# Clearing a scatter buffer from another queue and in four pieces, with more row slots and an early residual, in a two-layer decoder

## The chip, the cores and the metric

One core of one Trainium2 chip runs the whole program. The metric is the time on the device in microseconds (us). Five engines work side by side and meet at semaphores: TensorE (PE) multiplies and transposes, VectorE (DVE) and ScalarE (ACT) do the arithmetic around it, GpSimd (POOL) does some of that and issues the indirect transfers, and SyncE (SP) issues most of the plain transfers. SP, ACT and POOL each have a queue of transfers of their own, and 16 DMA engines carry them out.

## The reference, cut to what matters

Four sequences of 256 tokens, 256 channels, float32, pass two decoder layers. Each part is followed by an addition of its input (the residual) and a layer normalisation.

```
layer 0: attention with a triangular solve (16 heads of 16)
         four gated experts on a context, chosen by token id
         mixture of 16 experts, 4 per token:
           logits = x @ router_weight.T + router_bias;  top 4, softmax -> score
           out = sum_e score[t, e] * (((up + 1) * glu) @ down_proj[e] + down_proj_bias[e])
layer 1: retention (4 heads of 64), a recurrence over the tokens, 32 small experts per sequence
```

## The kernel before

The program is six stages, one after the other, each a block that all engines enter and leave together: attention, the four experts by token, the mixture of 16 experts ("router stage"), retention, recurrence, and the mixed experts. Leaving a block takes a drain of every engine. A batch is one of the four sequences.

The mixture is done sparsely through a buffer in HBM, `rows_x`, of 18432 rows of 273 words: 256 channels, the number of the token that the row belongs to, and 16 scores. In the second stage every token is scattered by POOL into four rows of it, one per chosen expert (32 indirect transfers, eight per batch, L1173). Each expert's rows fill whole blocks of 128 rows; rows that no token takes must be blank and point to a waste row. So the kernel writes `rows_x` full with a constant row (`blank`) first, and zeroes two HBM arrays `sums` of 1152 rows of 256. These three transfers, 19656 KB and twice 1152 KB, are issued at the very start by ACT (L397, L400), ahead of its first copies. Their semaphore `cleared` is waited for only by POOL ahead of the first scatter. The first ACT instructions (L403, L404) wait for ten transfers of constants and weights that SP issues at the start; PE's first transposes (L702) need the result of L404.

Attention runs batch by batch. Late in each batch's preparation, in `invert`, SP issues two small transfers inside SBUF, `left_t<-nm_t` (24 KB each, L389); PE waits for them in the numerators (L777). The next transfers on SP's queue are the batch's residual input `x_res` (L378) and the next-but-one batch's input `x_in` (L383).

In the second stage, for batch b, PE transposes the normalised output of batch b-1, multiplies the gated hidden values by the second weights for four experts e, and after e = 1 computes the router's logits of batch b-1 (L1203) from `xt`, which ACT copies at L903. DVE then selects the top four (`select`), adds the residual for batch b (L1152), and computes the slots (`locate`).

The router stage goes over 47 blocks j of 128 rows. SP loads block j from `rows_x` into one of `XS` = 6 slots `xb` (L1321); from j = 6 on a load waits until the add of block j-6 has landed. PE transposes it (L1434) two iterations ahead of its use, computes the bias product and gate and up projections (L1442, L1444), transposes the hidden values (L1453), and multiplies down (L1461) two iterations later. ACT scales the result by the row's score into `y` (L1350), and POOL adds it to `sums[j % 2]` at the rows' token numbers by an indirect adding transfer (L1423), each waiting for the one before it on the same array. With j = 6 SP also issues nine loads for the retention stage. After the loop, PE transposes the scores (L1486), ACT copies them (L1364), PE multiplies them by the down-projection biases (L1493), DVE adds the residual `xn` into `base` (L1393), SP loads both `sums` back in eight transfers (L1328), and DVE adds both to `base` (L1400, L1401), normalises all four batches together (statistics L1403, aggregates L1406, L1408, a power on POOL L1425, scaling L1413), and PE transposes (L1499) for ACT's copies to `xt` (L1367).

Of the kernel before, what the change touches and what calls it, by code (L numbers as in the profile page):

```python
# [15 lines left out]
F32 = mybir.dt.float32  # L16
# [5 lines left out]
P = 128  # L22
NB, T, C = 4, 256, 256
TB = T // P
# [9 lines left out]
WIDE = C + 17  # L34
NEG = -1.0e30
# [92 lines left out]
def build(nc, io, consts, out, debug=None):  # L128
    with ExitStack() as ctx:
# [18 lines left out]
        g["sums"] = [nc.dram_tensor(f"sums_{s}", (NB * T + P, C), F32, kind="Internal").ap() for s in range(2)]  # L148
# [51 lines left out]
def layer0_attention_in(nc, io, consts, bank, g, sb, sem, dram):  # L200
# [90 lines left out]
    with nc.Block() as block:  # L291
# [102 lines left out]
        def _(act):  # L394
            act.dma_start(blank[:], consts["blank"]).then_inc(blank_in, 16)
            act.wait_ge(blank_in, 16)
            act.dma_start(g["rows_x"].rearrange("(a p) c -> p a c", p=P),  # L397
                          blank[:].rearrange("p (a c) -> p a c", a=1).broadcast_to([P, ROWS // P, WIDE])).then_inc(g["cleared"], 16)
            for s in range(2):
                act.dma_start(g["sums"][s].rearrange("(a p) c -> p a c", p=P),  # L400
                              blank[:, 0:C].rearrange("p (a c) -> p a c", a=1).broadcast_to([P, NB * TB + 1, C])).then_inc(g["cleared"], 16)
# [465 lines left out]
class Norm:  # L867
# [5 lines left out]
    def __init__(self, nc, g, sb, out_bank, before, links_before=None):  # L873
        self.nc, self.bank = nc, out_bank
        self.xn, self.xt, self.ident, self.neg_half, self.passed = (g[n] for n in ("xn", "xt", "ident", "neg_half", "passed"))
        self.y, self.ys = sb("y", [P, TB, C]), sb("ys", [P, TB, C])
        self.stats, self.mv, self.rstd = sb("stats", [P, TB, 6]), sb("mv", [P, TB, 2]), sb("rstd", [P, TB])
# [64 lines left out]
def layer0_experts_by_token_in(nc, io, bank, g, sb, sem, dram):  # L942
# [37 lines left out]
    with nc.Block() as block:  # L980
# [184 lines left out]
        def _(pool):  # L1165
            def scatter(b):
                pool.wait_ge(slot_s, b + 1)
                pool.wait_ge(row_s, b + 1)
                if b == 0:
                    pool.wait_ge(g["cleared"], 16 * 3)  # L1170
# [11 lines left out]
        def _(pe):  # L1182
# [34 lines left out]
            for b in range(NB):  # L1217
# [10 lines left out]
                for e in range(E):  # L1228
                    pe.wait_ge(hid_s, b * E + e + 1)
# [6 lines left out]
                    if b and e == 1:  # L1236
                        logit(b - 1)
# [42 lines left out]
def layer0_experts_by_router_in(nc, io, consts, bank, g, sb, sem, dram):  # L1280
# [5 lines left out]
    XS, YS = 6, 4  # L1286
# [10 lines left out]
    y = sb("yw", [P, YS, C])  # L1297
    ones3 = cast[0:3, P:2 * P]
    score_t = sb("score_t", [E, NT * P])
    base, part0, part1 = (gu_flat[:, NB * T * 2 * i:NB * T * 2 * (i + 1)].rearrange("p (b t c) -> p b t c", b=NB, t=TB) for i in range(3))  # L1300
# [790 lines left out]
```

## Time and profile before

| | |
|---|---|
| median of 3 runs | 1133.92 us (1131.31 to 1135.7) |
| the profiled execution's own time | 1133.19 us |
| its span, first to last instruction | 1131.4 us |
| attention, experts by token | 0 to 526, to 628.4 us |
| router stage | 628.4 to 863.5 us |
| retention, recurrence, mixed experts | to 968, to 1063, to 1131.4 us |
| busy over the span: PE, DVE, ACT, POOL | 743.2, 612.1, 307.6, 182.4 us |
| mean granted TensorE clock | 0.766 of full speed |

The stages follow each other, so each has a limit of its own, and the shares over the span say little. A time in the profile counts from the first instruction; an instruction's row has its start, its length, and in brackets how long its engine had been idle before it and what ended that.

### The profile page before, as it was taken

How to read it: one execution, taken by the hardware profiler on the slowest of the kernel's cores; microseconds unless marked ns; L12 is line 12 of the kernel's file. 1: busy time of each engine (PE TensorE's matmuls, PEld its weight loads, DVE VectorE, ACT ScalarE, POOL GpSimd, SP SyncE). 2: the span in 40 equal slices, each digit the busy share in tenths (PEclk: the TensorE clock that was granted, in tenths of full speed). 3: DMA queues.
4: the chain of work that ended last, by engine and by line, in shares of the span. 5: the costliest groups of instructions: out<-in, count | busy, mean ns of one | idle time of the engine just before them, and what ended most of it. 6: DMA issues, size and time to landing. Idle time of an engine off the chain costs nothing. (4 is left out here: it accounts for less than half of the span.)

```text
span 1131.4 us, 16325 instructions
## 1 busy us (share of the span) xinstructions
PE 743.2 (66%) x5441; PEld 539.2 (48%) x5441; DVE 612.1 (54%) x1695; ACT 307.6 (27%) x723; POOL 182.4 (16%) x153
## 2 busy tenths in 40 slices
PE   0025659967996898894993669999985675011186
PEld 0014347756765787783882234444444454000075
DVE  1006897695778778413686122222234786788523
ACT  0016367126703831401231112222322111001100
POOL 0002020020002000000046123333330010122200
PEclk9997676568666856755996789999986987555588
DMA  9990000000000000003922153443444000000001
GB/s 296 310 291 1 21 1 1 1 3 21 2 1 3 11 2 3 11 2 112 400 69 93 52 129 63 68 68 63 68 88 153 29 1 0 0 0 0 1 0 38
DMA packets 62080, 70.09 MB, mean 62 GB/s; under 512 B 5552, under 2 KB 56224, under 8 KB 62000
## 3 DMA queue, kind: packets, MB, share of 16 engines
q1 hardware_dynamic: 32768, 35.78, 9.7%
q10 hardware_dynamic: 20928, 22.63, 7.1%
q0 software_dynamic: 8304, 10.64, 5.8%
q8 instruction: 47, 0.77, 0.3%
q14 instruction: 33, 0.27, 0.1%
HBM read 34.62 MB, written 34.17 MB: 61 GB/s over the span
## 5 line engine op out<-in xcount | busy, mean ns | idle before, releaser
L1382 DVE TENSOR_SCALAR l0f_uc<-ps 128x256 f32<-128x256 f32 x47 | 20.0, 425 | 150.5 <-PE ps L1444 150.5
L1444 PE MATMUL ps<-l0f_wgu,l0f_xbt 128*128 x188 | 96.3, 636 | 0.0
L1423 POOL DMA_INDIRECT sums<-l0f_yw,l0f_xb x47 | 72.8, 1550 | 142.9 <-ACT l0f_yw L1350 98.9
L670 POOL COPY l0a_right<-l0a_left 128x512 bf16<-128x512 bf16 x24 | 24.1, 1049 | 295.4 <-DVE l0a_left L519 295.4
L805 PE MATMUL ps<-l0a_u,l0a_e_t 32*32 32x16 f32 (+2 forms) x768 | 69.7, 209 | 1.9 <-ACT l0a_u L456 1.7
L612 DVE TENSOR_TENSOR l0a_invt<-l0a_inv,l0a_low 128x110 f32<-128x110 f32 (+35 forms) x244 | 67.0, 316 | 2.1
L801 PE MATMUL ps<-l0a_u,l0a_e_t 128*32 128x16 f32 x512 | 57.1, 216 | 6.4 <-ACT l0a_u L456 6.3
L805 PEld LDWEIGHTS ps<-l0a_u,l0a_e_t 32*32 32x32 f32 (+2 forms) x768 | 54.5, 141 | 9.3 <-issue 4.7
L542 DVE TENSOR_REDUCE l0a_rowmax<-ps 128x2 f32<-128x512 f32 x64 | 44.2, 690 | 24.2 <-PE ps L748 23.6
L702 PE MATMUL ps<-ident,l0a_x_in 128*128 128x128 f32 x16 | 4.4, 429 | 77.1 <-ACT l0a_identb L404 77.1
L448 ACT ACTIVATE l0a_e_nat<-ps,l0a_negmax 128x256 f32<-128x256 f32 (+1 forms) x128 | 51.8, 452 | 10.9 <-DVE l0a_negmax L548 10.8
L745 PE MATMUL ps<-l0a_masks,l0a_identb 128*128 128x256 bf16 x128 | 47.7, 373 | 10.2 <-ACT l0a_e_nat L448 8.8
L819 PE MATMUL ps<-l0a_rhs,l0a_inv_t 32*32 32x16 f32 x896 | 50.8, 206 | 5.2 <-DVE l0a_rhs L565 5.1
L609 DVE TENSOR_TENSOR l0a_inv<-l0a_inv,l0a_invt 128x110 f32<-128x110 f32 (+35 forms) x244 | 53.1, 259 | 0.1
L468 ACT ACTIVATE l0a_e_t<-ps 128x768 f32<-128x768 f32 x64 | 47.3, 831 | 21.4 <-PE ps L780 21.2
L819 PEld LDWEIGHTS ps<-l0a_rhs,l0a_inv_t 32*32 32x32 f32 x896 | 47.8, 146 | 10.5 <-issue 10.0
L777 PE MATMUL ps<-l0a_masks,l0a_identb 128*128 128x256 bf16 x128 | 39.3, 307 | 16.5 <-DMA l0a_left_t<-l0a_nm_t 8.5
L1461 PE MATMUL ps<-l0f_wd,l0f_hidt 128*128 x188 | 50.0, 390 | 0.0
L1444 PEld LDWEIGHTS ps<-l0f_wgu,l0f_xbt 128*128 128x128 f32 x188 | 32.8, 194 | 34.7 <-issue 34.7
L456 ACT COPY l0a_u<-ps 32x128 f32<-32x128 f32 x64 | 15.7, 256 | 123.6 <-PE ps L819 123.4
L500 DVE TENSOR_TENSOR l0a_beta<-ps,l0a_bb 128x16 f32<-128x16 f32 x8 | 1.4, 175 | 87.9 <-PE ps L711 87.5
L801 PEld LDWEIGHTS ps<-l0a_u,l0a_e_t 128*32 128x32 f32 x512 | 42.5, 145 | 13.2 <-issue 8.7
(362 smaller groups left out, 1714.5 us busy)
## 6 DMA issues: line engine op xcount, KB each, us to landing
rows_x<-blank ACTq DMA_DIRECT2D x1, 19656.0 KB, 73.5
l0f_wgu<-in_L_ffn_gate_up_proj SPq DMA_DIRECT2D x8, 1024.0 KB, 10.9
l0f_xb<-rows_x SPq DMA_DIRECT2D x47, 136.5 KB, 2.1
l0f_wd<-in_L_ffn_down_proj SPq DMA_DIRECT2D x8, 512.0 KB, 11.2
sums<-blank ACTq DMA_DIRECT2D x2, 1152.0 KB, 44.8
l0f_wgu<-sums SPq DMA_DIRECT2D x8, 256.0 KB, 4.3
l1m_wv<-in_L_ffn_w_v SPq DMA_DIRECT2D x1, 2048.0 KB, 9.7
l1m_wo<-in_L_ffn_o_weights SPq DMA_DIRECT2D x1, 2048.0 KB, 15.1
```

The lines of the kernel that those rows point to most:

```text
L448: ex = nc.scalar.activation(e_nat[:, h, lo:hi], sc[:, lo:hi], ACT.Exp, scale=0.25, bias=negmax[:, s, h:h + 1], accum_out=den[:, s, h:h + 1])
L468: nc.scalar.activation(e_t[:, k, 2 * p:2 * p + 2, :], src, ACT.Exp, scale=0.25).then_inc(e_t_s, 1)
L542: nc.vector.tensor_reduce(rowmax[:, 0, k, 2 * p:2 * p + 2], sc[:, :, 0:2 * P], AX, ALU.max)
L609: ins = nc.vector.tensor_tensor(part, part, tmp, ALU.add)
L612: ins = nc.vector.tensor_tensor(tmp, inv[:, 0:k, j:j + 1].broadcast_to([P, k, hi - lo]), col, ALU.mult)
L745: nc.tensor.matmul(dst[:, P:3 * P], identb[:], masks[:, k, :], start=True, stop=False, skip_group_check=True)
L801: mm = nc.tensor.matmul(dst, e_t[:, 0, h, P + Q * q:P + Q * q + Q], u1[:, 0, h, 0:D], start=True, stop=(q == 0), tile_position=(0, Q * q))
L805: mm = nc.tensor.matmul(dst, e_t[0:Q * q, 0, h, lo:lo + Q], u1[0:Q * q, t, h, 0:D], start=(t == 0), stop=True, tile_position=(0, Q * q))
L819: mm = nc.tensor.matmul(bank(SOLVE_BANK[gr])[rows, i * D:i * D + D], inv_t[rows, 1 - t, h, :], src, start=True, stop=True, tile_position=( ...
L1423: pool.indirect_dma_start(g["sums"][j % 2], at, y[:, j % YS, :], None, compute_op=ALU.add).then_inc(added[j % 2], 16)
L1444: mm = nc.tensor.matmul(bank(j % 2), xbt[:, j % 2, k, :], gu_flat[:, bass.ds(e * (4 * F) + k * 2 * F, 2 * F)], start=False, stop=(k == CC ...
L1461: mm = nc.tensor.matmul(bank(6 + j % 2)[:, 0:C], hidt[:, j % 2, k, :], wd_flat[:, bass.ds(e * (2 * C) + k * C, C)], start=(k == 0), stop=( ...
```

## The change

- The constant row is loaded by SP. ACT no longer issues any clearing transfer. In `invert`, for each batch, behind the two `left_t` transfers, SP now issues a quarter of `rows_x` (4608 rows) and a quarter of each `sums` (288 rows from 96 partitions): twelve transfers in place of three. POOL waits for all twelve ahead of the first scatter.
- In the second stage the logits of batch b-1 are computed ahead of the wait for e = 1 rather than behind its products.
- In the router stage there are ten slots of rows (`XS` = 10) on five semaphores (`XI` = 5); a load also waits for the load five before it. The nine retention loads move with `XS` from j = 6 to j = 10.
- The score transposes, ACT's copy and the bias products move from behind the loop to ahead of PE's first row transposes. DVE adds the residual to the products in place, in `xn`, ahead of its loop. SP waits for it behind the load of block 1, then stores `xn` (1024 KB) over the zeroes in `sums[0]`; POOL's first add waits for that store. PE's first two `turn_hidden` and `down` wait until the banks are free of bias products.
- At the end `base` and its adds are gone: per batch DVE adds the two loaded sums, takes statistics, and hands POOL a power of two columns; it scales batch b-1 behind the measures of batch b.

```diff
+            sp.dma_start(blank[:], consts["blank"]).then_inc(blank_in, 16)
...
                     sp.dma_start(left_t[96:99, k, :, :], nm_t[48 * k:48 * k + 48, :]).then_inc(nm_rows, 16)
+                if type(i) is int and i == 0:
+                    sp.wait_ge(blank_in, 16)
+                sp.dma_start(g["rows_x"][bass.ds(i * (ROWS // NB), ROWS // NB), :].rearrange("(a p) c -> p a c", p=P),
+                             blank[:].rearrange("p (a c) -> p a c", a=1).broadcast_to([P, ROWS // NB // P, WIDE])).then_inc(g["cleared"], 16)
+                for s in range(2):
+                    sp.dma_start(g["sums"][s][bass.ds(i * (SUMS // NB), SUMS // NB), :].rearrange("(a p) c -> p a c", p=96),
+                                 blank[0:96, 0:C].rearrange("p (a c) -> p a c", a=1).broadcast_to([96, SUMS // NB // 96, C])).then_inc(g["cleared"], 16)
...
-            act.dma_start(blank[:], consts["blank"]).then_inc(blank_in, 16)
-            act.wait_ge(blank_in, 16)
-            act.dma_start(g["rows_x"].rearrange("(a p) c -> p a c", p=P),
-                          blank[:].rearrange("p (a c) -> p a c", a=1).broadcast_to([P, ROWS // P, WIDE])).then_inc(g["cleared"], 16)
-            for s in range(2):
-                act.dma_start(g["sums"][s].rearrange("(a p) c -> p a c", p=P), ...).then_inc(g["cleared"], 16)
...
                 for e in range(E):
+                    if b and e == 1:
+                        logit(b - 1)
                     pe.wait_ge(hid_s, b * E + e + 1)
...
-                    if b and e == 1:
-                        logit(b - 1)
...
-    XS, YS = 6, 4
+    XS, XI, YS = 10, 5, 4
...
-                sp.dma_start(xb[:, j % XS, :], g["rows_x"][bass.ds(at, P), :]).then_inc(x_in[j % XS], 16)
+                if j >= XI:
+                    sp.wait_ge(x_in[j % XI], 16 * (j // XI))
+                sp.dma_start(xb[:, j % XS, :], g["rows_x"][bass.ds(at, P), :]).then_inc(x_in[j % XI], 16)
+                if j == 1:
+                    sp.wait_ge(base_s, NB)
+                    sp.wait_ge(g["cleared"], 16 * 3 * NB)
+                    sp.dma_start(g["sums"][0][0:NB * T].rearrange("(n p) c -> p n c", p=P), xn[:].rearrange("p b t c -> p (b t) c")).then_inc(stored, 16)
...
             pe.wait_ge(w_in, 16 * (E + 1))
+            for t in range(NT):
+                mm = nc.tensor.transpose(bank(0, 2)[0:E, t * P:t * P + P], row[:, t, C + 1:C + 1 + E], ident[:])
+            mm.then_inc(st_psum, 1)
+            pe.wait_ge(st_s, 1)
+            for b in range(NB):
+                for t in (2 * b, 2 * b + 1):
+                    mm = nc.tensor.matmul(bank(4 + b)[:, t % 2 * C:t % 2 * C + C], score_t[:, t * P:t * P + P], bd[:], start=True, stop=True)
+                mm.then_inc(st_psum, 1)
...
+            for b in range(NB):
+                tiles = slice(TB * b, TB * b + TB)
+                dve.wait_ge(part_in[b], 32)
+                link(nc.vector.tensor_tensor(y[:, tiles], part1[:, b], part0[:, b], ALU.add))
+                for n in range(TB * b, TB * b + TB):
+                    st = nc.vector.bn_stats(stats[:, n], y[:, n])
+                link(st)
+                for n in range(TB * b, TB * b + TB):
+                    ag = nc.vector.bn_aggr(mv[:, n], stats[:, n])
+                link(ag)
+                nc.vector.tensor_scalar(rstd[:, tiles], mv[:, tiles, 1], LN_EPS, None, ALU.add).then_inc(norm.var_s, 1)
+                if b:
+                    scale(b - 1)
+            scale(NB - 1)
```

## Rows read from the trace of the kernel before

**Rows 1.** Timeline from the start: start, length (us), engine, line, operation [idle before].
```profile
4.30 66.02 ACTq L400 DMA_DIRECT2D sums<-blank  x1
...
7.19 0.84 SPq L373 DMA_DIRECT2D l0a_bb<-in_L_attn_bb  x1
...
74.46 1.28 ACT L403 ACT_TABLE_LOAD   x1 [74.46 <-issue]
75.75 1.04 ACT L403 CAST l0a_masks<-l0a_e_nat 128x1024 bf16<-128x1024 f32 x1
...
77.09 1.08 PE L702 MATMUL ps<-ident,l0a_x_in 128*128 128x128 f32 x4 [77.09 <-ACT l0a_identb L404]
```

**Rows 2.** Issues of transfers: KB each, median us from issue to landing.
```profile
sums<-blank ACTq DMA_DIRECT2D x1, 1152.0 KB, 75.9
...
l0a_bb<-in_L_attn_bb SPq DMA_DIRECT2D x1, 8.0 KB, 8.2
...
l0f_xb<-rows_x SPq DMA_DIRECT2D x47, 136.5 KB, 2.1
```

**Rows 3.** One stretch of the start: busy by engine, PEclk, DMA share, GB/s.
```profile
5.00:10.00 5.00, 0.00 (x0) 0.00 (x0) 0.62 (x3) 0.00 (x0) 0.00 (x0) 1.00 0.97 320
```

**Rows 4.** Timeline, attention and its third input's transposes.
```profile
129.24 1.72 SPq L389 DMA_DIRECT2D l0a_left_t<-l0a_nm_t  x2
...
L702 PE MATMUL ps<-ident,l0a_x_in x4: 421/421/474, 208.6 to 209.3; 128*128 128x128 f32 x4
```

**Rows 5.** Waits, 250 to 275 us: us in total, times, longest.
```profile
PE ps L777 <- DMA l0a_left_t<-l0a_nm_t: 2.8, 1, 2.8
```

**Rows 6.** Timeline of the second stage, batch 3.
```profile
593.85 0.57 ACT L903 COPY xt<-ps 128x512 f32<-128x512 f32 x1
...
596.46 3.70 PE L1232 MATMUL ps<-ct,l0x_hid 128*128 128x256 f32 x16
```

**Rows 7.** The second stage's end and the router stage's start.
```profile
L980 POOLq DRAIN  x1: 14005/14005/14005, 614.2 to 614.2; - x1
...
631.64 0.66 PE L1434 MATMUL ps<-ident,l0f_xb 128*128 128x128 f32 x2 [19.68 <-DMA l0f_xb<-rows_x]
...
634.26 1.28 ACT L1342 ACT_TABLE_LOAD   x1
...
641.37 0.39 PE L1442 MATMUL ps<-l0f_bias,l0f_cast 3*128 x1
```

**Rows 8.** Timeline of the block loop: two early blocks, then three late rows.
```profile
670.21 1.03 PE L1461 MATMUL ps<-l0f_wd,l0f_hidt 128*128 x4
...
673.74 1.03 PE L1461 MATMUL ps<-l0f_wd,l0f_hidt 128*128 x4
...
820.33 1.55 POOL L1423 DMA_INDIRECT sums<-l0f_yw,l0f_xb  x1 [2.71 <-ACT l0f_yw L1350]
...
826.29 0.44 PE L1434 MATMUL ps<-ident,l0f_xb 128*128 128x128 f32 x2 [0.34 <-DMA l0f_xb<-rows_x]
...
830.97 0.39 PE L1442 MATMUL ps<-l0f_bias,l0f_cast 3*128 x1
```

**Rows 9.** Timeline: the bias products behind the loop.
```profile
836.76 1.04 PE L1486 MATMUL ps<-ident,l0f_row 128*16 128x128 f32 x8
...
838.88 6.20 PE L1493 MATMUL ps<-l0f_bd,l0f_score_t 16*128 16x256 f32 x16 [1.09 <-ACT l0f_score_t L1364]
```

**Rows 10.** The stretch of those products: busy by engine, PEclk, DMA share, GB/s.
```profile
838.88:845.10 6.22, 6.20 (x16) 4.43 (x16) 1.29 (x2) 0.00 (x0) 1.55 (x1) 0.58 0.51 78
```

**Rows 11.** The end of the router stage: timeline, and the drain (ns).
```profile
846.62 0.69 DVE L1400 TENSOR_TENSOR l0f_wgu<-l0f_wgu 128x512 f32<-128x512 f32 x1 [0.21 <-DMA l0f_wgu<-sums]
...
858.20 2.67 DVE L1413 TENSOR_SCALAR xn<-l0f_wgu,l0f_norm_mv,l0f_norm_rstd 128x256 f32<-128x256 f32 x8 [1.86 <-POOL l0f_norm_rstd L1425]
...
862.70 0.59 ACT L1367 COPY xt<-ps 128x512 f32<-128x512 f32 x1 [0.27 <-PE ps L1499]
...
L1312 POOLq DRAIN  x1: 5611/5611/5611, 856.5 to 856.5; - x1
```

More of the change, by code:

```diff
@@ L34 @@
 WIDE = C + 17
+SUMS = NB * T + P
 NEG = -1.0e30
@@ L147, in build @@
         g["rows_x"] = nc.dram_tensor("rows_x", (ROWS, WIDE), F32, kind="Internal").ap()
-        g["sums"] = [nc.dram_tensor(f"sums_{s}", (NB * T + P, C), F32, kind="Internal").ap() for s in range(2)]
+        g["sums"] = [nc.dram_tensor(f"sums_{s}", (SUMS, C), F32, kind="Internal").ap() for s in range(2)]
         g["blank"] = sb("blank", [P, WIDE])
@@ L1296, in layer0_experts_by_router_in @@
     hidt = sb("hidt", [P, 2, CC, P])
-    y = sb("yw", [P, YS, C])
+    y = sb("yw", [P, NT, C])
     ones3 = cast[0:3, P:2 * P]
     score_t = sb("score_t", [E, NT * P])
-    base, part0, part1 = (gu_flat[:, NB * T * 2 * i:NB * T * 2 * (i + 1)].rearrange("p (b t c) -> p b t c", b=NB, t=TB) for i in range(3))
+    part0, part1 = (gu_flat[:, NB * T * 2 * i:NB * T * 2 * (i + 1)].rearrange("p (b t c) -> p b t c", b=NB, t=TB) for i in range(2))
     part = (part0, part1)
-    norm = Norm(nc, g, sb, bank(6), 2)
+    norm = Norm(nc, g, sb, bank(6), 2, buffers=False)
     stats, mv, rstd = sb("norm_stats", [P, NT, 6]), sb("norm_mv", [P, NT, 2]), sb("norm_rstd", [P, NT])
-    x_in = [sem(f"x_in_{n}") for n in range(XS)]
+    x_in = [sem(f"x_in_{n}") for n in range(XI)]
     added = [sem(f"added_{n}") for n in range(2)]
@@ L1348, in weigh @@
                     act.wait_ge(added[j % 2], 16 * ((j - YS) // 2 + 1))
-                act.wait_ge(x_in[j % XS], 16 * (j // XS + 1))
+                act.wait_ge(x_in[j % XI], 16 * (j // XI + 1))
                 nc.scalar.activation(y[:, j % YS], bank(6 + j % 2)[:, 0:C], ACT.Copy,
                                      scale=xb[:, j % XS, bass.ds(e + (C + 1), 1)]).then_inc(y_s, 1)
+            act.wait_ge(st_psum, 1)
+            nc.scalar.copy(score_t[:], bank(0, 2)[0:E, :]).then_inc(st_s, 1)
             for j in range(2):
@@ L1362, in _ @@
                 weigh(j)
-            act.wait_ge(st_psum, 1)
-            nc.scalar.copy(score_t[:], bank(0, 2)[0:E, :]).then_inc(st_s, 1)
             for b in range(NB):
@@ L1404, in _, with scale @@
-            link(st)
-            for n in range(NT):
-                ag = nc.vector.bn_aggr(mv[:, n], stats[:, n])
-            link(ag)
-            nc.vector.tensor_scalar(rstd[:], mv[:, :, 1], LN_EPS, None, ALU.add).then_inc(norm.var_s, NB)
-            dve.wait_ge(norm.rstd_s, norm.before + NB)
-            for b in range(NB):
+            link = Link(dve, link_s, 3 * NB, 0)
+            def scale(b):
+                dve.wait_ge(norm.rstd_s, norm.before + b + 1)
                 for t in range(TB):
@@ L1421, in _ @@
                     pool.wait_ge(added[j % 2], 16 * (j // 2))
+                elif j == 0:
+                    pool.wait_ge(stored, 16)
                 at = bass.IndirectOffsetOnAxis(ap=xb[:, j % XS, C:C + 1].bitcast(I32), axis=0)
                 pool.indirect_dma_start(g["sums"][j % 2], at, y[:, j % YS, :], None, compute_op=ALU.add).then_inc(added[j % 2], 16)
-            pool.wait_ge(norm.var_s, norm.before + NB)
-            nc.gpsimd.tensor_tensor(rstd[:], rstd[:], neg_half[:, 0:NT], ALU.pow).then_inc(norm.rstd_s, NB)
+            for b in range(NB):
+                pool.wait_ge(norm.var_s, norm.before + b + 1)
+                tiles = slice(TB * b, TB * b + TB)
+                nc.gpsimd.tensor_tensor(rstd[:, tiles], rstd[:, tiles], neg_half[:, 0:TB], ALU.pow).then_inc(norm.rstd_s, 1)
         @block.tensor
@@ L1429, in turn @@
             def turn(j):
-                pe.wait_ge(x_in[j % XS], 16 * (j // XS + 1))
+                pe.wait_ge(x_in[j % XI], 16 * (j // XI + 1))
                 if j >= 2:
@@ L1481, in _ @@
                 down(j, es[j])
-            pe.wait_ge(gs_s, BLOCKS)
-            pe.wait_ge(uc_s, BLOCKS)
-            for t in range(NT):
-                mm = nc.tensor.transpose(bank(0, 2)[0:E, t * P:t * P + P], row[:, t, C + 1:C + 1 + E], ident[:])
-            mm.then_inc(st_psum, 1)
-            pe.wait_ge(st_s, 1)
-            pe.wait_ge(xt_s, BLOCKS)
-            pe.wait_ge(ht_s, BLOCKS)
-            for h in range(2):
-                for t in range(4 * h, 4 * h + 4):
-                    mm = nc.tensor.matmul(bank(2 + t // 2)[:, t % 2 * C:t % 2 * C + C], score_t[:, t * P:t * P + P], bd[:], start=True, stop=True)
-                mm.then_inc(st_psum, 1)
             for b in range(NB):
```

40 lines of the change are left out of this document (17 added, 23 removed).

## The prediction

> **What bounds the kernel now.** The stages run one after another, so I read each for the wait that ends last in it. First the timeline from the start: for 77 us nothing computes. ACT's issue of its second clearing transfer lasts 66.02 us, a third follows, and only at 74.46 us does ACT reach its first work; its cast and PE's first transposes at 77.09 follow at once [rows 1]. What the cast waits for otherwise had been there long: the last of the ten constant loads was issued at 7.19 and landed 8.2 us later, at 15.4 [rows 1, 2]. So some 60 us at the start are ACT standing in its own issue behind a full queue, not data that is missing.
>
> Then the timeline of the block loop. Between two early blocks, which are not short of rows, the same instruction recurs after 673.74 - 670.21 = 3.53 us [rows 8], PE without a gap. Over the whole loop it is slower: from block 2's bias product at 641.37 to block 46's at 830.97 are 44 steps in 189.6 us, 4.31 each [rows 7, 8]. A late block shows why: an add issued at 820.33 is followed by transposes of new rows at 826.29, which PE had waited for [rows 8]. These 5.96 us are the add's landing (about 3.8), and the load that waited for the slot (2.1 from issue to landing [rows 2]). With six slots, a block's rows are needed two iterations ahead of it and its slot comes free only after the add of the block six before: of six steps, four are taken by that lead and by the down product two iterations late, two are left for down product, scaling, add and load. About 8.3 us in two steps is 4.15 each. Slots bound the loop, not PE.
>
> Last, the tail: DVE starts on the loaded sums at 846.62, scales at 858.20 after 1.86 us of waiting for POOL, and ACT's last copy ends at 863.3 [rows 11].
>
> **The start.** ACT's three issues go. The cast then waits for the constants alone. SP's loads there are about 2.5 MB, now 2.6 with the blank row. At 320 GB/s, as the engines moved in the stretch from 5 to 10 us [rows 3], that is 8.2 us from the first data at about 3 us, plus a microsecond of landing: all there at about 12 us. The bounds: the last issue (now 7.7) plus the shortest landing of such a transfer, 2.1 [rows 2], is 9.8; and as late as before plus one more issue is 15.9, plus 1.28 if the table load should wait with the cast [rows 1]. In the router stage a table load of ACT stands at 634.26, long ahead of the input of the activation that wants it [rows 7], so I take it as hidden. The cast moves from 75.75 to 12: **63.7 us less**, bounds 58.5 and 66.
>
> **The clearing, moved.** A piece is (19656 + 2 x 1152) / 4 = 5490 KB, 5.6 MB. Before, 21.3 MB took 75.9 us [rows 2], 281 GB/s, so a piece takes 20 us; three issues a batch are now on SP's queue, and SP will stand in the second or third for most of it. Behind SP in batch 0 are x_res and x_in. The latter is wanted at 208.6, 79 us after 129.24 [rows 4]; 20 us plus 3 of landing fits. The later batches have the same order with about a hundred microseconds between. Cost 0. If that cover were gone, each batch would pay up to 20 us. What is critical is `left_t`, ahead of the piece: PE waits 2.8 us for it in a batch [rows 5]. I take no delay, because it is issued first; as bounds, 0 and one more such wait for each of four batches, 11 us. POOL's wait for all twelve comes 100 us after the last piece.
>
> The Trainium skill, DMA: Bandwidth & Descriptors, section Queues, rings and completion order, says that a ring takes descriptors in order and that a completion waits only for earlier writes of that engine. By it transfers behind `left_t` cannot hold its completion, the same sum. No row of this trace shows two such transfers in that order.
>
> **The logits.** In batch 3 `xt` is ready at 593.85 + 0.57 = 594.42, while e = 0 ends about half of 3.70 us ahead of the logits, near 594.0 [rows 6]. So PE would wait 0.4 us and finish e = 3 at about 600.5 rather than 600.16, while DVE gets the logits some 1.2 us sooner and has its selection done about when the sums come. The adding of y starts where the later of the two ends; both move by less than a microsecond in opposite directions. I take 0, bounds -1 and +1 over three batches.
>
> **The router stage's start.** The previous stage ends with POOL's drain, 614.2 + 14.0 = 628.2 [rows 7]. PE then has the score transposes and the bias products ahead of the rows. Eight transposes took 1.04 us at full clock [rows 9], 2.1 at half; 1.09 us of waiting for ACT's copy; 6.20 us of products at a granted clock of 0.58, so mostly at the lower of its two levels, 1.2 GHz [rows 9, 10]. From 628.5: 638.0. PE's first row transposes were at 631.64 [rows 7], so these are 6.4 late. Part comes back: block 0 ran at the low clock before, and now follows nine microseconds of PE work. Then SP: DVE's last add at 638.8, the store of 1.05 MB at 281 GB/s is 3.7 us plus issue and landing, and the rows of block 2 queue behind it: there at 644.5 (bounds 642 from a load alone, 648 if the store runs at half rate). PE transposes block 2 then, and block 1's step of 2.7 us leads to block 2's bias product at 647.7 instead of 641.37: **6.3 us more**, bounds 3 and 10.
>
> The Trainium skill, TensorE: Matmul & The Clock Gate, Part 4, says transposes by PE do not count as activity that releases the clock. By it the products alone would start the rise, as they do in row and sum here; if the rise came during them, the sum would be about 1 us less.
>
> **The loop.** Ten slots leave six steps, not two, for the 8.3 us: 1.4 us a step. The adds on one array follow each other by about 4 us, 2 a block; POOL's issue is 1.55 [rows 8]. So PE's 3.53 is next. From block 2: 43 steps of 3.53 and one of 3.3 (no row transposes in the last) are 155.1, block 46 at 802.8 against 830.97, so 28.2 less, with the late start counted. The retention loads now go when SP has load 10 out, near 657; SP is through them at 665, and load 11, wanted at about 676, lands by 671. The stall they made is gone too. **28.2 us less**, bounds 24.5 and 31.5.
>
> **The tail.** It begins 15.7 us behind block 46's bias product, as before. The score transposes and products leave it, but the loads hid these. Four adds of 0.69 go [rows 11]. DVE's work from the first add to the end of scaling is 14.25 us, less 1.86 of waiting, less 2.9 of adds, plus some 1.5 of extra semaphore steps: 11, so scaling ends at 857.6 in the old time, and one batch's transposes and copy at 859.5. But POOL's drain lasted 3.9 us beyond its 1.67 us power [rows 11]; behind the fourth power at about 856.3 it ends at 861. Against 863.5: **2.5 us less**, bounds 1 and 4.
>
> **The sum.** 63.7 + 28.2 + 2.5 = 94.4. The profiled execution took 1133.19 us, 1.8 more than its span of 1131.4, and stands 0.7 under the median of 1133.92. 1133.2 - 94.4 = 1038.8; for `left_t` I add 1: **1040**.
>
> **The rivals.**
> *The ten slots do nothing and the loop keeps its old step* (adds or clock bound it). For: every POOL issue was close behind both y and an earlier landing. Against: 3.53 with adds running [rows 8]. With 4.15 a step, 44 steps cost 27 us more: 1067. Chance 0.10.
> *Constants come late, or attention is slowed by the pieces beside it* (instruction loads and small transfers share the engines): +5 to +20, 1045 to 1060; for it speaks the 8.2 us landing of 8 KB beside the clearing [rows 2]. Chance 0.13 for over 1050.
> *The left rows are held until the piece behind them is written.* Four times 20 us: 1120. Against it is the order of issue. Chance 0.03. *It ends slower than before* if also a piece takes over 24 us, since four such holds eat 94 us; at 40 us, half the rate, it gives 1200. Chance 0.02.
>
> The forecast with 1040 has 0.70; 0.02 is left for something much better. The range 1027 to 1062 takes in the bounds of the terms and the milder rival. A difference of under 0.5% can't be told from no change here. Faster by over 0.5%: 0.97, within: 0.01, slower: 0.02.
>
> **What would show it.** In the profile after: PE's first transposes near 13 us; an SP issue of a clearing transfer lasting over 10 us in each batch, with PE's wait for `left_t` still about 3 us; block 2's bias product about 6 us later after the drain than before; a step of 3.53 us from there on with no wait of PE for rows; POOL's drain ending the router stage. I'd be wrong if attention from PE's first transposes took longer than before (449 us), if PE still waited for rows, or if its clock fell below full in the loop.

## The result and the profile after

The changed kernel took 1045.81 us (median of 10 runs, 1042.84 to 1048.27), against 1135.46 us for ten runs of the kernel before beside it: a ratio of 0.9206, 95% interval 0.9177 to 0.9235. The forecast was 1040, the range 1027 to 1062. The profiled execution took 1042.77 us, its span is 1041.0, so 90.4 us less than before. Executions come in two states, and one of the first kernel with seven slots, 1094.6 us, was in the slower one and is left out of its total below.

The stages, from PE's first instruction and then from barrier to barrier:

| us | before | after | difference | forecast |
|---|---|---|---|---|
| until PE's first instruction | 77.1 | 14.9 | -62.2 | -63.7 |
| attention | 449.0 | 452.3 | +3.3 | +1 |
| experts by token | 102.3 | 102.7 | +0.4 | 0 |
| router stage | 235.1 | 206.5 | -28.6 | -30.7 |
| retention | 104.6 | 101.8 | -2.8 | 0 |
| recurrence, mixed experts | 163.2 | 162.7 | -0.5 | 0 |

The start, in the timeline of after (start, length, engine, line, operation, idle time before it and what ended it), answers to [rows 1]:

```profile
0.73 1.28 ACT L405 ACT_TABLE_LOAD   x1 [0.73 <-PEq L2095]
...
6.16 0.52 SPq L375 DMA_DIRECT2D l0a_bb<-in_L_attn_bb  x1
13.59 1.04 ACT L405 CAST l0a_masks<-l0a_e_nat 128x1024 bf16<-128x1024 f32 x1 [11.57 <-DMA l0a_bb<-in_L_attn_bb]
...
14.93 1.09 PE L704 MATMUL ps<-ident,l0a_x_in 128*128 128x128 f32 x4 [14.93 <-ACT l0a_identb L406]
```

ACT has its table at 2.0 us and then waits only for the last constant, 13.59 - 6.16 = 7.4 us behind that load's issue. No issue of 66 us stands in front of it. In the twelve later profiles, whose start is the same but for one that issues the whole clearing there, PE's first instruction came between 12.64 and 15.56 us.

In batch 0 of attention, SP's queue now reads so (compare [rows 4]; `sums<-blank` is two issues in one row):

```profile
68.60 1.73 SPq L391 DMA_DIRECT2D l0a_left_t<-l0a_nm_t  x2
70.37 0.43 SPq L394 DMA_DIRECT2D rows_x<-blank  x1
70.86 11.98 SPq L397 DMA_DIRECT2D sums<-blank  x2
83.21 0.87 SPq L380 DMA_DIRECT2D l0a_x_res<-in_x  x1
```

The issues of transfers (KB each, median us to landing) answer to [rows 2]:

```profile
rows_x<-blank SPq DMA_DIRECT2D x4, 4914.0 KB, 18.7
...
sums<-xn SPq DMA_DIRECT2D x1, 1024.0 KB, 4.8
```

SP stands 12 us behind its own piece, in each batch. The piece's own issue takes 0.43 us; it is the next issue on the queue that stands, 10.6 us for the first of the two sums here. Nobody wants what SP issues after that: `x_res` goes out at 84 and is first used at 202.

The router stage's start, PE and SP, answers to [rows 7]; the stage begins at 569.9:

```profile
570.04 1.87 PE L1488 MATMUL ps<-ident,l0f_row 128*16 128x128 f32 x8 [16.52 <-PEq L983]
...
573.00 7.19 PE L1493 MATMUL ps<-l0f_bd,l0f_score_t 16*128 16x256 f32 x16 [1.09 <-ACT l0f_score_t L1363]
...
580.12 1.11 PE L1451 MATMUL ps<-ident,l0f_xb 128*128 128x128 f32 x4
...
580.95 0.40 SPq L1330 DMA_DIRECT2D sums<-xn  x1
...
586.20 0.44 PE L1451 MATMUL ps<-ident,l0f_xb 128*128 128x128 f32 x2 [0.64 <-DMA l0f_xb<-rows_x]
...
589.64 0.38 PE L1459 MATMUL ps<-l0f_bias,l0f_cast 3*128 x1
```

From block 2's bias product, the last row, to block 46's at 744.89 are 155.2 us, against 189.6 [rows 7, 8]; every one of the 43 steps from block 2 to block 45 is 3.53 or 3.54 us. The 0.64 us at 586.20 is PE's only wait for rows in the stage.

The tail, answering to [rows 11]: block 46's bias product, then the sums, the last scaling, the last copy, and the drain in ns:

```profile
744.89 0.39 PE L1459 MATMUL ps<-l0f_bias,l0f_cast 3*128 x1
...
760.86 0.69 DVE L1417 TENSOR_TENSOR l0f_yw<-l0f_wgu 128x512 f32<-128x512 f32 x1 [11.31 <-DMA l0f_wgu<-sums]
...
764.41 0.69 DVE L1417 TENSOR_TENSOR l0f_yw<-l0f_wgu 128x512 f32<-128x512 f32 x1 [1.58 <-DMA l0f_wgu<-sums]
...
772.30 0.74 DVE L1411 TENSOR_SCALAR xn<-l0f_yw,l0f_norm_mv,l0f_norm_rstd 128x256 f32<-128x256 f32 x2 [0.26 <-POOL l0f_norm_rstd L1442]
...
774.24 0.59 ACT L1376 COPY xt<-ps 128x512 f32<-128x512 f32 x1 [0.41 <-PE ps L1516]
```

```profile
L1315 POOLq DRAIN  x1: 4732/4732/4732, 771.4 to 771.4; - x1
```

ACT is done at 774.8, and the drain ends at 776.1: the drain ends the stage.

### The profile page after: what moved, and what is told of

It reads as the page before. It is cut to its first block and busy times, and to the rows that moved or that the text cites. A ratio compares the mean times of both kernels' runs of the same rounds, so it can differ in the third digit from the quotient of the medians.

```text
span 1041.0 us, 16346 instructions
## 1 busy us (share of the span) xinstructions
PE 734.5 (71%) x5441; PEld 540.6 (52%) x5441; DVE 610.7 (59%) x1694; ACT 305.2 (29%) x723; POOL 183.8 (18%) x156
## 5 line engine op out<-in xcount | busy, mean ns | idle before, releaser
L458 ACT COPY l0a_u<-ps 32x128 f32<-32x128 f32 x64 | 15.7, 256 | 123.7 <-PE ps L821 123.4
L779 PE MATMUL ps<-l0a_masks,l0a_identb 128*128 128x256 bf16 x128 | 39.8, 311 | 16.4 <-DMA l0a_left_t<-l0a_nm_t 8.7
L748 PE MATMUL ps<-l0a_right_t,l0a_left_t 96*128 96x256 bf16 x128 | 48.4, 378 | 0.0
L1351 ACT ACTIVATE l0f_gs<-ps 128x256 f32<-128x256 f32 x47 | 18.1, 384 | 100.0 <-DVE l0f_uc L1396 100.0
```

Of the source, the lines that this page charges most:

```text
L748: nc.tensor.matmul(dst[:, 0:2 * P], left_t[0:96, k, h, P:T], right_t[0:96, h, :], start=False, stop=True, skip_group_check=True)
```

## The experiments

Twelve runs were made, of ten new kernels, one of them twice, and of after again. Their ratios are to the kernel before on the same chip and in the same call; the stage times come from their profiles. The questions were three: is the start's gain due to the queue or to the pieces; are ten slots what frees the loop; and what do the moved products and the attention stage's 3 us cost.

**The clearing alone.** The kernel before, with the pieces on SP and nothing else of the change (the first two hunks of the diff).

> The kernel before with only the clearing moved to SP's queue in four pieces. Theory: the gain at the start is ACT's stand in its own issue and nothing else of the change adds to it. PE's first transposes at 15 us instead of 77, attention from there 449 to 453 us, the router stage 235 us as before: about 1075 us, 60 less than before. Rival: the pieces beside attention take part of it back, 10 us or more: 1085 or above.

Measured: 1078.0 us, ratio 0.9434 (0.9407 to 0.9462). PE's first instruction at 13.90, attention 454.2, router stage 241.5, block 2 to block 46 in 195.8 us. The start is the clearing's alone. Attention is 1 us above the 449 to 453 expected and the router stage 6 us above its 235. The loop keeps its slow step. That it takes 195.8 us, against 189.6 in the profile before, is not due to the pieces: the next kernel has the old router stage and no pieces, and its loop takes 194.9. Beside these two the kernel before took 1142.31 and 1139.07 us, and 1135.46 beside after; whether the chip is the cause stays open.

**The queue without the pieces.** The kernel before, with its three whole transfers issued by SP behind the last constant.

```diff
             sp.dma_start(bb[:], ...).then_inc(consts_in, 16)
+            sp.wait_ge(blank_in, 16)
+            sp.dma_start(g["rows_x"]...whole...).then_inc(g["cleared"], 16)
+            for s in range(2):
+                sp.dma_start(g["sums"][s]...whole...).then_inc(g["cleared"], 16)
```

> The kernel before with nothing changed but the queue of the clearing: the same three whole transfers (20 MB) issued by SP behind the last constant instead of by ScalarE ahead of its cast. It tells the queue from the pieces. My theory: the 62 us at the start come from ScalarE no longer standing behind the transfers, and any queue that no early work needs gives them: TensorE's first instruction at 14 us as in after. What pieces add is that SP is free: here SP stands until about 75 us, so batch 1's x_in, wanted at about 66 us, lands near 80, and VectorE waits: attention longer than with pieces by 10 to 16 us, total 1087 to 1093 against 1078 with pieces. The rival (the 20 MB themselves slow the first batch, wherever they are issued, through the constants' transfers or the instruction supply): TensorE starts at over 20 us, or the first batch lasts over 60 us instead of 53. The other rival (nothing in batch 0 or 1 waits for SP): total 1078, pieces were not needed.

Measured: 1102.01 us, ratio 0.9667 (0.9637 to 0.9697). The queue of SP and the first instruction behind it:

```profile
7.28 74.35 SPq L381 DMA_DIRECT2D sums<-blank  x2
81.67 3.29 SPq L392 DMA_DIRECT2D l0a_x_in<-in_x  x1
85.00 1.72 SPq L398 DMA_DIRECT2D l0a_left_t<-l0a_nm_t  x2
...
91.18 1.09 PE L704 MATMUL ps<-ident,l0a_x_in 128*128 128x128 f32 x4 [22.71 <-DMA l0a_x_in<-in_x]
```

TensorE starts at 15.56, where kernels with pieces start at 12.64 to 15.09: the start's gain is ACT's freedom, whatever the size of a piece. But attention takes 475.3 us, 21 more than with pieces, where I had expected 10 to 16, and the total lies above the 1087 to 1093 expected. I had counted only batch 1's input. The left rows of batch 0 stand on the same queue as well, issued at 85.00 instead of about 67 to 69, and the input late besides: from PE's first instruction to those left rows 69.4 us instead of 53.4, and 127.6 instead of 122.6 from there to the next. That is over the 60 us that I had named as a sign of the rival, a first batch slowed by the 20 MB themselves. Up to these rows it was not slowed: ACT had written `nm_t`, from which the left rows are taken, at 68.87, 53.3 us behind PE's first instruction, and 53.6 in after. Then the rows waited 16 us for SP. So moving the transfers gives the start, and cutting them or placing them keeps it.

**Slots of rows.** After with `XS` = 6, and with seven, in two forms. The first form with seven kept the line `sp.wait_ge(added[j % 2], ...)`: with an odd number of slots that is the other array than the one to which the slot's last block was added, so odd blocks still waited for the add of block j - 6, and even ones only for that of block j - 8. It doesn't test seven slots. The second form mends that:

```diff
-    XS, XI, YS = 10, 5, 4
+    XS, XI, YS = 7, 5, 4
...
-                    sp.wait_ge(added[j % 2], 16 * ((j - XS) // 2 + 1))
+                    sp.wait_ge(added[(j - XS) % 2], 16 * ((j - XS) // 2 + 1))
```

> The changed kernel with six slots of rows again. Theory: the slots alone set the step of the block loop: it goes back from 3.53 to about 4.13 us, with the stop at the retention loads, and block 2 to block 46 take about 190 us again instead of 155: about 1080 us. Rival: the loop owes its step to something else in the change (the first add's store, the bias products out of the way): under 1060 us.

> The changed kernel with seven slots. Theory: a slot is bound for four steps plus 8.3 us, so seven slots leave three steps for 8.3 us, 2.8 each, less than PE's 3.53: the full step of 3.53 from the first added slot. Only the nine retention loads, now behind load 7, make block 8 late by about 5.5 us: about 1051 us. Rival: the gain grows with each slot, a quarter of it for the first of four: about 1071 us.

> After with seven slots of rows instead of ten, and with the load's wait looking at the array to which the slot's last block was really added, so that loads run seven blocks ahead for odd and even blocks alike. My theory (one slot more than six already breaks the ring of load, compute, add, load; more slots only cover the late loads behind retention's 17 transfers): block steps of 3.53 us, and one longer step of 5 to 6 us more near block 7 to 9, so 155 + 5.5 = 161 us from block 2 to block 46, total about 1051. The rival (the ring is longer than seven steps of 3.53 us, and ten are needed): steps of over 3.7 us throughout, over 165 us from block 2 to block 46, total over 1056. If the run with six slots was slow for another reason than the slots: near 195 us, total 1083.

| | block 2 to 46 | router stage | total | ratio |
|---|---|---|---|---|
| six slots | 194.7 us | 244.6 | 1082.83 | 0.9474 (0.9448 to 0.95) |
| seven, first form | 198.7 | 249.7 | 1083.66 | 0.946 (0.9415 to 0.9505) |
| seven, mended | 163.6 | 213.3 | 1050.71 | 0.9235 (0.9184 to 0.9287) |
| ten (after) | 155.2 | 206.5 | 1045.81 | 0.9206 (0.9177 to 0.9235) |

PE's waits for rows from 570 to 780 us (us in all, times, longest), with six slots and with seven, mended. The six-slot kernel's stage lasts until 818.6, and over all of it the waits are 27.7 us in 27:

```profile
PE ps L1451 <- DMA l0f_xb<-rows_x: 26.2, 26, 7.8
```

```profile
PE ps L1451 <- DMA l0f_xb<-rows_x: 6.2, 2, 5.8
```

With seven the one long wait stands behind the retention loads. SP issues those from 596.94 to 603.03, then the next block's rows, and PE has stood by then:

```profile
603.87 33.73 SPq L1326 DMA_DIRECT2D l0f_xb<-rows_x  x9
```

```profile
610.53 0.69 PE L1451 MATMUL ps<-ident,l0f_xb 128*128 128x128 f32 x2 [5.75 <-DMA l0f_xb<-rows_x]
...
612.86 0.60 PE L1459 MATMUL ps<-l0f_bias,l0f_cast 3*128 x1
```

That step took 10.6 us and the next 4.8, so 8.4 in all where I had expected 5.5: PE had waited 5.75, and came back at the low clock (the bias product takes 0.60 us here, 0.39 a moment before). All other steps are 3.53. So the slow step is gone with the seventh slot, and the three beyond it buy only cover for the retention loads. These 8.4 us are read from the loops; the ratios of seven and ten slots overlap. What eight or nine would do wasn't tried. The run with six slots has all the other edits and is no faster than the clearing alone (0.9474 against 0.9434, its router stage 3.1 us longer): without slots the early products only cost. With slots they are no gain either, as far as the profiles show: they stand for the 6.7 us by which block 2 is later behind the barrier, and the stage's tail is 1.0 us shorter. No run has ten slots with the products left behind the loop, so what the change would take without this edit was not measured.

**The logits.** After, with `logit(b - 1)` back behind the matmuls of e = 1.

> After with the logits' matmuls of the experts by token back at their old place, behind expert 1's second matmuls instead of ahead of them: the one moved edit that the prediction put at 0 (within 1 us either way). My theory: by-token stage 102.7 us within 0.5, total as after within 0.2%. The rival (the earlier logits let the last select and rank start earlier, or delay the experts): that stage longer or shorter by over 1 us.

Measured: 1046.6 us, ratio 0.917 (0.9132 to 0.9209), the by-token stage 102.3 us against 102.7 and 103.1 in two profiles of after. The edit is worth nothing that can be told.

**The products moved further.** After, with the score transposes, the copy, the products, the adds and the store behind the last `rank` of the by-token stage, under POOL's drain of 14 us:

```diff
             rank(NB - 1)
+            pe.wait_ge(slot_s, NB)
+            ... eight score transposes, wait for ACT's copy, eight bias products ...
...
             tabulate()
+            for b in range(NB): ... xn[:, b] = bank(2 + b) + xn[:, b] ...
```

> The changed kernel with the score transposes, ACT's copy, the bias products, DVE's four adds and the store into the first sum moved into the stage before, behind the last ranking, where PE idles 16.5 us until POOL has issued its scatters and drained. Theory: these cost 6.8 us on the path at the router stage's start and are hidden there: block 2's bias product 13 us after the drain instead of 19.7, about 1039 us. Rival: block 2's rows are what is late anyway, or the store delays the scatters: 1044 to 1048 us.

Measured: 1038.58 us, ratio 0.9088 (0.9066 to 0.9109). Block 2's bias product came 12.7 us behind the barrier instead of 19.7, the router stage took 198.4. But the drain was longer, 16.4 us, and the by-token stage took 105.1. To tell the store from chance, and to compare it on one chip with after, three kernels ran together: after, this one again, and one in which only the store stays in the router stage.

> The changed kernel itself, unaltered, on the same chip as the two that follow, so that they can be compared with it: near 0.92 of the kernel before.

> The kernel of the earlier run bias_stage2 again, beside after on one chip. My theory (block 2 starts 6 us earlier after the barrier, by-token stage 2 us longer because the store runs beside the last scatters and the drain waits for both): 3.5 to 6 us below after, ratio about 0.4% to 0.5% lower. The rival (what the first run showed beyond that was the clock's phase): no more than 2 us below after.

> As bias_stage2_again, but the store of the residual stays in the router stage, issued behind the loads of blocks 0 and 1 as in after; only the score transposes, the copy, the bias products and the adds run behind the last rank of the by-token stage. My theory (the store lengthened the drain there): by-token stage 103 us instead of 105.2, block 2 still 12.6 us behind the barrier, so about 2 us below bias_stage2_again and 6 to 8 us below after. The rival (the drain was longer for the adds of VectorE or the products, not for the store): by-token stage still 105 us, same as bias_stage2_again. Another (the first scatter-add now waits for the store again): block 4 or 5 later by some us.

| | total | ratio | by token | block 2 behind barrier | router stage |
|---|---|---|---|---|---|
| after | 1043.42 | 0.9207 (0.9175 to 0.924) | 103.1 | 19.7 | 205.7 |
| moved, again | 1038.66 | 0.9148 (0.9114 to 0.9182) | 102.9 | 13.8 | 199.6 |
| moved, store later | 1036.24 | 0.9149 (0.9113 to 0.9186) | 102.5 | 14.1 | 199.4 |

The move is worth about 6 us in the profiles, and shows in one place only, the 5.6 to 5.9 us between barrier and block 2. That is 1.1 to 1.4 us less than in the first run, where block 2 had come at 12.7. By the medians it is worth 4.8 and 7.2 us, with intervals of the ratios that just overlap after's. The store's place makes no difference that can be told. My explanation of the long by-token stage falls: the same kernel's drain, in its two profiles, was

```profile
L985 POOLq DRAIN  x1: 16395/16395/16395, 555.4 to 555.4; - x1
```

```profile
L985 POOLq DRAIN  x1: 14080/14080/14080, 557.0 to 557.0; - x1
```

What made the first longer stays open. What starts the router stage once the products are gone is the first load of rows, 7.35 us of PE's idle time in the kernel with the later store:

```profile
552.40 1.87 PE L1257 MATMUL ps<-ident,l0f_row 128*16 128x128 f32 x8 [2.21 <-DVE l0x_slot L1109]
555.37 7.19 PE L1262 MATMUL ps<-l0f_bd,l0x_sz 16*128 16x256 f32 x16 [1.09 <-ACT l0x_sz L1024]
569.90 0.45 PE L1462 MATMUL ps<-ident,l0f_xb 128*128 128x128 f32 x1 [7.35 <-DMA l0f_xb<-rows_x]
```

**The 3 us in attention.** All kernels with single pieces lose 3.3 to 3.6 us between the left rows of batch 1 and those of batch 2, the profile with six slots 6.5. Attention as a whole varies more than that: 450.5 to 457.3 us over these ten profiles, against 449.0 in the one of before. Part of this is behind the last left rows, where after and the kernel with the later store have 77.8 us and the others 80.0 to 81.1, as before has 80.0. So after's +3.3 is +3.4 in the segment, +1.5 ahead of the first left rows, +0.6 in the two other segments, and -2.2 behind the last. Within the segment, aligned instruction by instruction, the shift arises in one place: where PE enters its loop over the middle batches and transposes at L731, and its wait is put down to nothing but issue. Two kernels took that apart: after with each piece of `rows_x` written a second time into a spare array, and the kernel with the later store, with the whole clearing behind batch 0's left rows and none in later batches.

```diff
+                sp.dma_start(g["spare_rows"][bass.ds(i * (ROWS // NB), ROWS // NB), :]...).then_inc(g["cleared"], 16)
```

```diff
                 if type(i) is int and i == 0:
                     sp.wait_ge(blank_in, 16)
-                sp.dma_start(g["rows_x"][...quarter i...]...)
+                    sp.dma_start(g["rows_x"]...whole...), and both sums whole
```

> After, with each batch's piece of the cleared rows also written into a spare array of the same size, so that about 1.8 times as much is cleared in each batch. My theory of the 3 us that the attention stage lost (TensorE's instruction supply is late at a branch of the loop while a piece is in flight, once, so it depends on whether a transfer moves at that moment, not on its size): the stage grows again only where the longer transfer reaches further branches, by 0 to 4 us from 452, and TensorE's idle time put down to issue grows by as much; total 1046 to 1050. The rival (SP stands behind the full queue, and x_in, x_res and left_t come late): SP stands 37 us longer in each batch, the loads of the next batch are issued later, and VectorE and TensorE wait for them: the stage grows by over 8 us, total over 1054. A third (the loss has nothing to do with the clearing transfers but with the code's place): 452 us unchanged and the same stall at the same branch, total 1046.

> bias_early with the whole clearing (20 MB, three transfers) issued by SP once, behind batch 0's left rows, and none in the other batches. SP then stands from about 68 to about 140 us; what is queued behind it is batch 0's x_res, wanted at 202 us, and the input of batch 2, wanted near 190. My theory (the 3 us that attention lost are TensorE's instruction supply at the loop's turn, slowed by the piece of batch 1 that moves beside it; nothing moves there now): the segment between the left rows of batches 1 and 2 lasts 106 us as in the kernel before, instead of 109.5, TensorE's wait put down to issue there is about 4 us in all instead of 6 to 8, attention about 449 us. The total would be about 3 us below bias_early, ratio 0.912, which the total alone can't tell. The rival (the loss is of the code's place or of the clock, not of the transfer beside it): 109.5 us and the same stall as in after. Another (the whole clearing beside batch 0 delays that batch, or SP comes late with x_in): the segment between the left rows of batches 0 and 1 longer than 123 us.

Measured: doubled 1054.79 us, 0.9267 (0.9237 to 0.9297); whole in batch 0 1040.71 us, 0.9115 (0.9082 to 0.9149). The two long issue waits of L731 in the timeline, before, after, and doubled (there L734):

```profile
274.06 1.83 PE L729 MATMUL ps<-l0a_identb,l0a_left 128*96 128x128 bf16 x15 [3.06 <-issue]
276.85 3.45 PE L729 MATMUL ps<-l0a_identb,l0a_left 128*96 128x128 bf16 x31 [0.95 <-issue]
```

```profile
215.90 1.83 PE L731 MATMUL ps<-l0a_identb,l0a_left 128*96 128x128 bf16 x15 [4.48 <-issue]
219.04 5.00 PE L731 MATMUL ps<-l0a_identb,l0a_left 128*96 128x128 bf16 x49 [1.31 <-issue]
```

```profile
214.87 1.83 PE L734 MATMUL ps<-l0a_identb,l0a_left 128*96 128x128 bf16 x15 [6.56 <-issue]
221.47 4.21 PE L734 MATMUL ps<-l0a_identb,l0a_left 128*96 128x128 bf16 x49 [4.78 <-issue]
```

| moving beside it | PE's issue waits at that line | from left rows 1 to 2 | clock |
|---|---|---|---|
| nothing: before | 4.0 us | 106.1 us | 0.69 |
| nothing: whole clearing at the start, on SP | 4.3 | 108.6 | 0.65 |
| nothing: whole clearing in batch 0 | 4.7 | 108.6 | 0.65 |
| a piece: after, twice | 5.8, 6.6 | 109.5, 109.4 | 0.66, 0.67 |
| a piece: six slots | 8.2 | 112.6 | 0.65 |
| a piece: clearing alone | 7.6 | 109.6 | 0.69 |
| a doubled piece | 11.3 | 113.0 | 0.67 |

In sum the waits order themselves by what moves beside them: the three kernels with nothing have 4.0 to 4.7 us, all ten profiles with single pieces 5.8 to 8.2, the doubled one 11.3. Taken one by one they say more. The first wait is 2.9 to 3.4 us with nothing beside it, 4.5 to 7.0 beside a single piece, and 6.56 beside the doubled one: not longer for the size. The second is 0.9 to 1.5 us in every kernel but the doubled one, because a single piece is over by then (in after the DMA engines' busy share is 0.49 over the first wait and 0.03 from 216 to 219 us). Only the doubled piece still moves there, and the wait is 4.78. Doubled, batch 3 has another of 5.67 us at 426.91, again with the transfer beside it, and attention takes 458.9. So these waits are longer while a bulk transfer moves, and a longer transfer reaches more of them. That it is TensorE's instructions that come late there is argued, since the profile shows nothing that PE waited for. Nor is every such wait longer: the longest, in batch 0 at L777 (L779 in after), is 7.31 us before with no transfer beside it, 7.04 in after and 7.29 doubled with one; VectorE is busy through it, so it may be of another kind. What the doubled run shows is my theory in kind, but not in size: I had put the stage's growth at 0 to 4 us and the total at 1046 to 1050. The total of 1054.79 is past the 1054 that I had named for the rival, that SP comes late. Yet nothing waited for SP, which now stands 30 us a batch: PE's waits for the left rows are 8.7 us as in after, and there is none for `x_in` or `x_res`. The profiled execution took 1050.1; where the others lost 3 to 7 us more is not known.

With the whole clearing in batch 0 my expectation was missed. Attention took 455.6 us, not 449, and 5.1 more than in its base, the kernel with the later store. The segment came back only from 109.4 to 108.6, not to 106. The segment before it took 123.6 us, past the 123 named for the other rival, and there SP did come late: batch 2's input, wanted at 148.5 and not near 190, was issued at 144.32, and PE waited 2.73 us for it. How much of the 3.3 us is these waits is not settled, for the granted clock differs as well, 0.65 against before's 0.69, and PE is busy 4.0 us longer (91.73 and 87.74). The segment's window in this kernel is the first of the two below; the second is that of the clearing alone:

```profile
192.30:300.90 108.60, 91.73 (x976) 73.30 (x975) 77.55 (x240) 45.96 (x119) 8.98 (x9) 0.65 0.02 7
```

```profile
189.90:299.50 109.60, 87.65 (x976) 70.28 (x975) 76.58 (x236) 45.75 (x119) 9.00 (x9) 0.69 0.21 58
```

The clearing alone, at before's clock and with before's PE time, loses 3.5 us, as much as its issue waits have grown (3.6): at equal clock the whole loss is the wait. The first has its waits back and is still 2.5 us above before, beside the lower clock; that the clock causes this is argued from PE's busy time, not shown. Against it stands that nine of the ten profiles with single pieces have 109.4 to 109.7 us whatever their clock: the five lowest, 0.66 to 0.67, have waits of 5.8 to 7.0 us, the four highest, 0.69, of 7.3 to 7.7. So the piece costs 3.5 us where the clock is 0.69, and where it is 0.65 or 0.66 only 0.9 (109.5 against 108.6). Why the clock differs between kernels with the same code there stays open. In total, the whole clearing in batch 0 can't be told from its base (0.9115 against 0.9149, intervals overlapping, not the same chip).

## Why the prediction was right

**The start, right.** The term was 63.7, measured 62.2. ACT no longer stood behind its issues, and the table load was hidden. The size was 1.5 us off because the constants landed at 13.5, not 12: I had divided bytes by the 320 GB/s of [rows 3] and added a microsecond, where the last of ten loads took 7.4 us behind its issue, close to the 8.2 of [rows 2]. More than that can't be made of 1.5 us: with pieces, PE's first instruction lay between 12.64 and 15.09 us from profile to profile.

**The left rows, right; the attention term too small.** PE waited 8.5 us for the left rows before, in three waits, and 8.7 after:

```profile
PE ps L777 <- DMA l0a_left_t<-l0a_nm_t: 8.5, 3, 2.9
```

```profile
PE ps L779 <- DMA l0a_left_t<-l0a_nm_t: 8.7, 3, 2.9
```

So the transfers queued behind them hold nothing up. By the section of the Trainium skill's DMA: Bandwidth & Descriptors that the prediction names, completion waits for earlier writes only; the trace agrees. The 3.3 us that attention did lose came from the rival "attention is slowed by the pieces beside it", in its mildest form. I had given the instruction supply as one of its reasons, and priced it at 5 to 20. By my own list I would be wrong if attention took longer than 449 us, and on this point I was. The sum had put nothing for the pieces ("Cost 0"); its 1 us stood for the left rows, which cost 0.2. The size came out small partly by luck, since after's profile has one of the two short ends; the ten profiles with single pieces lie 1.5 to 8.3 us above before.

**The logits, right:** no difference.

**The router's start, right:** 6.3 forecast, 6.7 measured (13.0 to 19.7 us behind the barrier). PE's first row transposes came 10.2 us behind it, of 9.5 worked out, block 2's at 16.3 of 16.0. The granted clock (the eighth column) stayed at the lower level through the products and beyond, which is why they took 7.19 us rather than 6.20 [rows 9]:

```profile
573.00:580.20 7.20, 7.20 (x17) 5.22 (x18) 2.08 (x3) 0.00 (x0) 0.00 (x0) 0.50 0.08 19
580.20:584.00 3.80, 3.67 (x8) 1.81 (x9) 0.69 (x1) 2.03 (x3) 0.00 (x0) 0.50 0.57 190
584.00:587.00 3.00, 2.02 (x5) 0.34 (x4) 0.85 (x2) 0.71 (x2) 0.00 (x0) 0.78 0.84 244
587.00:593.00 6.00, 6.00 (x22) 3.15 (x22) 2.02 (x6) 1.26 (x5) 0.00 (x0) 1.00 0.43 120
```

The microsecond that an early rise would have given wasn't there.

**The loop, right to a tenth:** 155.1 forecast, 155.2 measured. That slots, not PE, set the old step is shown by the runs with six and seven, and PE's clock stayed at its full level from 587 us to the loop's end. The retention stall went too, but it was tied to the slots more closely than I wrote: with seven it costs 8.4 us.

**The tail, right in mechanism, 1.4 too large.** From block 46's bias product to the barrier were 32.5 us, now 31.5: 1.0 to 1.1 less instead of 2.5. As forecast, POOL's drain ends the stage (before, ACT's last copy did, at 863.3), 3.9 us behind its last power (772.26 to 776.1). The mis-sized step is DVE's 11 us from first add to the end of scaling, which took 12.2. Now that DVE does less ahead of them, it waits 1.58 us for the second pair of sums. The other 0.3 is that DVE's first add came 16.0 us behind block 46's bias product and not 15.7.

**What is left.** These terms give 62.2 - 3.3 + 28.6 = 87.5; the span fell by 90.4. Most of the rest, 2.8, is retention, which the change doesn't touch. That stage is not a constant: after took 101.8 us in one profile and 105.9 in the other, with the granted clock at 0.89 and 0.85. That the span came so near the forecast is in this part luck.

```profile
776.60:878.40 101.80, 66.78 (x332) 48.50 (x332) 71.69 (x193) 19.51 (x38) 7.04 (x8) 0.89 0.13 43
```

```profile
776.80:882.70 105.90, 70.50 (x332) 50.32 (x332) 71.76 (x192) 19.62 (x38) 7.03 (x8) 0.85 0.13 41
```

Against the forecast the misses are 1.5 (start), 2.3 (attention), 2.1 (router stage) and 0.4 (experts by token), less 3.3 in the last stages: 3.0, which is 1042.77 less the unrounded 1039.8. The median lies another 3.0 above the profiled execution; the second profile of after, with the longer retention, belongs to an execution of 1047.29.

## What to carry to other kernels

Behind a bulk transfer the engine stands in its next issue on the same queue, so ask of each which engine issues it and what stands behind it there; on the queue of an engine with early work it cost 62 us here, and on SP at the wrong moment 21. Where a loop is bound by a ring (load, lead, compute, add), count its steps and its latency: the seventh slot took 31 of the 39.5 us from this one (194.7 to 163.6 to 155.2; 34.4 us from the 189.6 of the profile before), and the rest was cover for a burst of other loads, to be counted separately. Work that is moved out of a tail should go where an engine idles anyway: ahead of the loop the bias products cost 6 us, under the previous stage's drain nothing that could be told.

## What the runs showed of the hardware

- The issue that follows a bulk transfer on the same queue lasts long, the bulk transfer's own does not: 66.02 us on ACT behind 19656 KB and 10.6 us on SP behind 4914 KB, where those transfers themselves were issued in 0.41 and 0.43 us.
- TensorE's wait for nothing but issue at the entry into a loop was 2.9 to 3.4 us with no bulk transfer beside it and 4.5 to 7.0 beside a 5.6 MB piece. Beside a doubled one it was 6.56, and the next wait, 0.9 to 1.5 us otherwise, was 4.78.
- The granted clock of one unchanged stage (retention) lay between 0.82 and 0.90 over fourteen profiles, and its time between 107.7 and 101.5 us.
- After 5.75 us of waiting in the loop with seven slots, TensorE's next bias product took 0.60 us rather than 0.39.
- GpSimd's drain lasted 3.9 us beyond its last instruction in the router stage, before and after alike.
